# One core: attention steps with both packs of score products ahead of one pass of the values' products

**Profiler page.** The page is one execution under the profiler, slowest core; times in us unless marked ns, Lnnn a source line. Parts: engine busy times, 40 slices in busy tenths (PEclk is TensorE's granted clock), DMA queues, the critical chain, the costliest instruction groups (busy, mean ns, idle before and its releaser), DMA issues.

```text
span 1348.7 us, 23308 instructions
## 1 busy us (share of the span) xinstructions
PE 1049.2 (78%) x8682; PEld 594.6 (44%) x8682; DVE 876.2 (65%) x1810; ACT 736.7 (55%) x1461; POOL 441.5 (33%) x562
## 2 busy tenths in 40 slices
PE   3834765693699999999999999999999678655760
PEld 2533664583333434343434444344333337555660
DVE  6494521342889999899888998999999215232232
ACT  3311221251078998787868888898888333221320
POOL 2035436436145432212502323111111442346244
PEclk9755877897569999798989999999999559777775
DMA  5612314235200040000220001300000212132323
GB/s 197 195 50 80 96 52 111 63 96 185 102 25 9 25 164 2 33 1 1 95 95 22 12 2 48 142 31 3 2 1 1 63 43 87 44 106 63 100 63 107
DMA packets 87920, 88.25 MB, mean 65 GB/s; under 512 B 8445, under 2 KB 71040, under 8 KB 87682
## 3 DMA queue, kind: packets, MB, share of 16 engines
q1 hardware_dynamic: 79618, 69.96, 16.2%
q0 software_dynamic: 8192, 16.79, 4.2%
HBM read 44.46 MB, written 42.21 MB: 64 GB/s over the span
## 4 chain that ended last, share of the span: by engine, by line
PE 56%; DVE 18%; another core or an unknown queue 11%; issue 6%; ACT 5%; DMA 1%; POOL 1%; SPq 0%; POOLq 0%; DVEq 0%; ACTq 0%
PE acc L2024 17%; DVE mxp L1523 10%; PE six L1995 9%; PE six L1812 5%; PE misc L1995 5%; PE six L1823 3%; PE acc L1837 3%; ACT PB L1080 2%; PE six L1837 2%; PE six L1801 1%; PE six L1961 1%; PE six L2008 1%; POOL hbs L611 1%; PE six L1956 1%
## 5 line engine op out<-in xcount | busy, mean ns | idle before, releaser
L1523 DVE TENSOR_REDUCE mxp<-six 128x2 f32<-128x1024 f32 x512 | 595.5, 1216 | 67.7 <-PE six L2008 64.3
L1080 ACT ACTIVATE PB<-six 128x512 f32<-128x512 f32 x679 | 383.3, 598 | 92.9 <-PE six L1995 48.4
L2024 PE MATMUL acc<-PB,Vg 128*32 128x256 f32 x4096 | 347.1, 413 | 23.0 <-ACT SC L1067 14.9
L2008 PE MATMUL six<-K,Q 32*128 32x512 f32 x1024 | 270.9, 528 | 26.3 <-issue 13.4
L1995 PE MATMUL six<-Q,K 32*128 32x512 f32 x679 | 283.8, 521 | 1.5 <-issue 1.5
L1412 DVE TENSOR_SCALAR PB<-six 128x512 f32<-128x512 f32 x96 | 64.0, 668 | 274.9 <-PE six L1812 131.9
L1080 ACT ACTIVATE PB<-misc 128x512 f32<-128x512 f32 x345 | 206.2, 598 | 50.2 <-PE six L1995 23.1
L975 ACT ACTIVATE PB<-six 128x512 f32<-128x512 f32 x96 | 55.7, 580 | 300.0 <-remote 161.9
L1995 PE MATMUL misc<-Q,K 32*128 32x512 f32 x345 | 178.4, 517 | 10.5 <-ACT PB L1080 10.5
L1995 PEld LDWEIGHTS six<-Q,K 32*128 32x128 f32 x679 | 112.2, 191 | 152.1 <-ACT PB L1080 78.6
L605 POOL DMA_INDIRECT xs<-hbs,dest x128 | 123.7, 966 | 138.7 <-DVE dest L1385 102.0
(11 more groups left out here) (326 smaller groups left out, 1107.3 us busy)
## 6 DMA issues: line engine op xcount, KB each, us to landing
yd<-PB SPq DMA_DIRECT2D x40, 256.0 KB
kq<-parts SPq DMA_DIRECT2D x16, 512.0 KB, 3.1
K<-kq SPq DMA_DIRECT2D x16, 512.0 KB, 4.3
Q<-kq SPq DMA_DIRECT2D x16, 512.0 KB, 5.9
xs<-turned SPq DMA_DIRECT2D x4, 1472.0 KB, 12.5
K<-xs SPq DMA_DIRECT2D x20, 256.0 KB
Q<-xs SPq DMA_DIRECT2D x20, 256.0 KB
kq<-parts SPq DMA_DIRECT2D x16, 256.0 KB, 3.5
```

What stands on the lines that cost most here:

```text
L1080: act.activation(PB[:, s % 3, j, :], scores, ACT.Exp).then_inc(G_("act_taken"), 1)
L1523: dve.reduce_max(dst, taken_slot("max", s, i).rearrange("p (a n) -> p a n", a=2), AX.X).then_inc(G_("max_taken"), 1)
L2008: ins = pe.matmul(slot[:, c * BLK:(c + 1) * BLK], Q[rows, G % NG, t * P:(t + 1) * P], K[rows, G % NG, th * BLK:(th + 1) * BLK], start=True ...
L2024: ins = pe.matmul(acc[RB * j:RB * (j + 1), n], Vg[:, G % 2, t, j, :], PB[:, s % 3, j, n], start=(t == 0 and half == 0), stop=(t == TPB - 1 ...
```

**Old kernel.**

- time, median of 3 runs (lowest to highest): 1345.62 us (1341.12 to 1345.98)
- profiled execution, time / span: 1350.69 us / 1348.7 us
- PE matmul, busy / share of the span: 1049.2 us / 78%
- PE weight load: 594.6 us / 44%
- VectorE: 876.2 us / 65%
- ScalarE: 736.7 us / 55%
- GpSimd: 441.5 us / 33%
- granted TensorE clock, mean: 0.849
- values' products (L2024): 4096 records, 347.1 us busy, mean 413 ns
- maxima (L1523): 512 reductions, 595.5 us busy, mean 1216 ns

**Task.**

```python
q = jnp.einsum('bse,hde->bhsd', x, Wq) + bq[None, :, None, :]
k = jnp.einsum('bse,hde->bhsd', x, Wk) + bk[None, :, None, :]
v = jnp.einsum('bse,hde->bhsd', x, Wv) + bv[None, :, None, :]
scores = jnp.einsum('bhsd,bhtd->bhst', q, k) / jnp.sqrt(jnp.asarray(D, x.dtype))
w = jax.nn.softmax(scores, axis=-1)
o = jnp.einsum('bhst,bhtd->bhsd', w, v)
...
return o @ Wo.T + bo
```

**Change tried.** The helper for the values' products loses its halves: it multiplies all 512 columns in four matmuls where it used to make four matmuls of 256 columns, twice. In the loop of steps it stood between the two packs (first half, step s - 1) and ahead of the first pack (second half, step s - 2). Now both packs come first, and the values' products of step s - 1 follow them. The waits that the first half had stand ahead of the whole pass; what is computed is the same.

```diff
--- before.py
+++ after.py
@@ -2009,22 +2009,19 @@
                                     K[rows, G % NG, th * BLK:(th + 1) * BLK], start=True, stop=True)
                 ins.then_inc(G_("max_filled"), 1)
 
-            def times_values(s, half):
+            def times_values(s):
 
                 G, kk = divmod(s, STEPS)
                 t = kk % TPB
-                if half == 0:
-                    pe.wait_ge(*act_taken("exp", s, HG - 1))
-                    if kk == 0:
-                        pe.wait_ge(G_("vg_ready"), G + 1)
-                    if t == 0 and s:
-                        pe.wait_ge(G_("acc_stored"), s // 8)
-                n = slice(half * BLK // 2, (half + 1) * BLK // 2)
+                pe.wait_ge(*act_taken("exp", s, HG - 1))
+                if kk == 0:
+                    pe.wait_ge(G_("vg_ready"), G + 1)
+                if t == 0 and s:
+                    pe.wait_ge(G_("acc_stored"), s // 8)
                 for j in range(HG):
-                    ins = pe.matmul(acc[RB * j:RB * (j + 1), n], Vg[:, G % 2, t, j, :], PB[:, s % 3, j, n],
-                                    start=(t == 0 and half == 0), stop=(t == TPB - 1), skip_group_check=True)
-                if half:
-                    ins.then_inc(G_("pv_done"), 1)
+                    ins = pe.matmul(acc[RB * j:RB * (j + 1), :], Vg[:, G % 2, t, j, :], PB[:, s % 3, j, :],
+                                    start=(t == 0), stop=(t == TPB - 1), skip_group_check=True)
+                ins.then_inc(G_("pv_done"), 1)
 
             def fill_for_act(s):
                 task = act_task(s)
@@ -2078,8 +2075,6 @@
             first_pass(STEP0, 1)
             for s in range(STEP0, STEP1):
                 fill_for_act(s)
-                if s > 1:
-                    times_values(s - 2, 1)
                 if s >= 0:
                     scores(s, 3)
                 if s + 1 < STEP1 - AHEAD:
@@ -2087,19 +2082,17 @@
                 if 0 <= s + 1 < STEP1:
                     scores(s + 1, 0)
                 fill_for_max(s + 1)
-                if s > 0:
-                    times_values(s - 1, 0)
                 if 0 <= s + 1 < STEP1:
                     scores(s + 1, 1)
                 if s + 1 < STEP1 - AHEAD:
                     first_pass(s + 1, 1)
                 if 0 <= s + 1 < STEP1:
                     scores(s + 1, 2)
+                if s > 0:
+                    times_values(s - 1)
                 if s // STEPS == GROUPS - 1:
                     routed_late(s % STEPS)
-            times_values(STEP1 - 2, 1)
-            times_values(STEP1 - 1, 0)
-            times_values(STEP1 - 1, 1)
+            times_values(STEP1 - 1)
             pe.wait_ge(G_("max_taken"), len(DR))
             pe.wait_ge(G_("act_taken"), len(AR))
             experts(1)
```

**Outcome.** New time over old: 1.0509, so slower.

The changed kernel takes 1412.36 us (median of 10 runs, 1405.63 to 1437.37) against 1341.63 us (10 runs, 1337.42 to 1347.62) for the kernel before: a ratio of 1.0509, 95% interval 1.0478 to 1.0539. Between the medians lie 70.7 us, or 0.28 us for each of the 256 steps.

The account below looks back on a forecast made before the run. The prediction took a TensorE-ScalarE loop over three banks as the bound, VectorE close behind. A bare step's 0.44 us loss was cut to 0.24 us net; 256 x 0.24 = 61 us gave about 1407 us, range 1375 to 1440.

Parts of the forecast that it names:

- The way: Direction of the whole kernel's time: slower 0.91, same 0.04, faster 0.05.
- the mechanism: Attention steps: the three-bank loop stays, nothing fills its 1.19 us wait, and all 512 columns stand behind the second pack.
- The loss that it took for a mean step: Attention steps: 0.24 us a step taken as net loss, 256 x 0.24 = 61 us.
- the first reason: Attention steps: VectorE, busy 2.42 us a step, already holds many steps above 2.18 us, so not all pay 0.44 us.
- The bare step: Attention step without side tasks: 1.19 + 0.43 + 1.0 = 2.62 us instead of 2.18 us, 0.44 us longer.
- One pass: Values' products: one pass costs less than two halves of 0.56 to 0.57 us, 1.0 us by estimate.
- Side work: Attention steps: some outputs' transposes and the wait for the accumulator's copy hide in the new gaps; no separate size given.
- A lower clock: Granted clock, 1.00 from 900 to 1000 us: if more idle time lowers it, the time gets worse; no size given.
- The way to a faster kernel: Attention steps: loop does not bind, a step falls to VectorE's 2.42 us, about 36 us won, 1310 us; faster 0.05.

**Why the prediction was right.**

The forecast was 1407 us for a slower kernel; it took 1412.36 us, against 1341.63 us before. The way and the mechanism held. The loss that it took for a mean step was too small, and the first reason that it gave for it did not hold; that the number came so close is in part luck.

**The main cause.** Scores go in turn through three PSUM banks, so the last score of a step's second pack waits until ScalarE has emptied the bank of the first pack's first score, 1.18 us after that was issued. The old order ran half of the values' products in that wait and the other half in the wait behind the second pack; the new one leaves the first wait empty and puts 0.99 us of values behind the second pack. A bare step, one without side tasks, went from 2.18 to 2.59 us. The proof is the fourth bank: with one product of each first-pass pair left out to free it, the new order took 1494.32 us with three score banks and 1334.73 us with four, and a step fell to 2.20 us. The old order with the same products left out took 1361.82 and 1341.33 us. Only the combination of new order and three banks is slow. A part of these differences is clock; in 48 steps (128 to 175) in which the granted clock was 1.00 in all four, the new order costs 16.48 us with three banks (142.91 against 126.43 us) and 4.50 us with four (125.94 against 121.44 us). So the bank accounts for about three quarters of the loss, and 0.09 us a step is left that no run explains.

**The bare step, said to grow from 2.18 to 2.62 us: right.** It was built as 1.19 us from pack to pack, 0.43 us to the start of the values, and 1.0 us for one pass; the trace after has 1.18, 0.42 and 0.99 us.

**One pass said to cost less than two halves, 1.0 us: right in size, and not because the pass is wider.** Two halves of 256 columns put one behind the other took 1.00 us, as much as the one pass (0.99 us). What costs is each turn from score products to values and back: a half between packs takes 0.56 to 0.57 us, so 0.13 us is saved by turning once. The wide pass in the old place, between the packs, did not help: 1417.14 us, with the idle wait moved to the other end of the step.

**The net loss of 0.24 us a step was too small, and VectorE is not what held it down.** The forecast cut the bare loss of 0.44 us to 0.24 us because VectorE was said to hold many steps above 2.18 us already, and because side work was said to hide; the figure itself was taken and not worked out. In the 48 steps from 128 to 175, at a granted clock of 1.00 in both kernels, the mean step went from 2.64 to 2.98 us, 0.34 us more, and over 112 steps 0.33 us. VectorE's 2.42 us a step, on which the first reason rested, is a mean over bare steps and steps with side work; of 69 steps without side work among steps 128 to 238, 58 took 2.3 us or less before, so VectorE held few of them, and they lost 0.40 us on average. The 42 steps with side work lost 0.20 us. Over the whole of attention, its stretches at the lower clock included, the loss is 75.0 us in the profiled executions, 0.29 us a step, and by the medians 70.7 us, 0.28 us a step, where the forecast had 61 us. It also started from 1345.62 us, 4 us above the later median of the kernel before, which made up for a part.

**Side work was said to hide in the new gaps: only partly.** The wait of the values for the copy of the accumulator, 14.9 us between 400 and 1100 us before, does not show in the waits after. The outputs' transposes, which stand between the two packs, do not vanish. In the timeline after:

```profile
914.09 0.50 PE L1995 MATMUL six<-Q,K 32*128 32x512 f32 x1
...
914.57 0.63 PE L1961 MATMUL six<-cst,SC 128*128 128x128 f32 x4
...
915.95 0.50 PE L2008 MATMUL six<-K,Q 32*128 32x512 f32 x2 [0.33 <-DVE mxp L1523]
...
917.38 0.49 PE L1995 MATMUL misc<-Q,K 32*128 32x512 f32 x1
```

The step that holds them lasts from 914.09 to 917.38, 3.29 us, 0.7 us above a bare one of 2.59 us: the second pack's maxima wait for VectorE as well (915.95). Before, the step that starts at 912.76 and holds such transposes took 3.20 us, 1.0 us above its bare step of 2.18 us; a third of the cost is hidden. The 27 such steps at full clock took 2.8 to 5.0 us before and mostly 3.3 us after.

**A lower clock was named as a way to get worse: it was not the cause here, but it is a danger nearby.** With the wide pass between the packs the granted clock over attention was 0.94, against 0.92 before, and attention still took 58.9 us longer; the changed kernel had 0.91. In the changed kernel the clock falls in places, for instance here:

```profile
727.44 1.06 PE L2022 MATMUL acc<-PB,Vg 128*32 128x512 f32 x8
...
729.54 0.50 PE L2008 MATMUL six<-K,Q 32*128 32x512 f32 x2 [0.60 <-DVE mxp L1523]
...
730.67 0.63 PE L1961 MATMUL six<-cst,SC 128*128 128x128 f32 x4 [0.63 <-DVE mxp L1523]
...
732.64 1.94 PE L2022 MATMUL acc<-PB,Vg 128*32 128x512 f32 x8
```

The pass goes from 1.06 us to 1.94 us after a stretch in which packs were held by VectorE, with 0.60 and 0.63 us of idle time in the rows ahead. The kernel in the new order with one product of each first-pass pair left out and three banks had 0.85 over attention and paid for it: its 48 steps at full clock take as long as the changed kernel's (142.91 and 143.01 us), but at the lower level a bare step takes 4.06 us. The Trainium skill, TensorE: Matmul & The Clock Gate, section A second HAM failure mode: psum-queue depth-cycling, describes a kernel whose short pauses between groups of matmuls, from cycling through PSUM banks, make the clock swing between its two levels. The rows above show short pauses and then the fall, but no run isolated what sends the clock down.

**The way to a faster kernel, 1310 us if the loop did not bind,** did not come: the loop binds. The kernel in which it is taken away by the fourth bank, with two products a step fewer, took 1334.73 us, and its steps took 2.62 us on average (128 to 175), not VectorE's 2.42 us.

**What to carry to other kernels.**

Where products go through a ring of banks, find for each product which earlier one must have left its bank, and how long that takes; work of another kind that stands in between is not in the way but fills that wait. Before moving it, add up what is then left in each of the step's waits: a shorter busy time of the engine (347.1 to 298.0 us for the values' products here) says nothing if the wait it filled remains. If the work is to be put together, give the ring one more bank first; with four banks both orders took the same time within 0.5%, though at full clock a step of the new order was still 0.09 us longer.

**What the runs showed that was not expected.**

Taking two products of 512 columns out of a step that waits made the kernel in the new order 82 us slower by the medians (1412.36 to 1494.32 us) and did not change its steps at full clock (48 steps in 143.01 and 142.91 us): TensorE spent more of attention at the lower clock (0.85 against 0.91 granted). The same cut in the old order cost 21 us (1361.82 against 1340.63 us), again with the same steps at full clock (126.43 against 126.51 us). Why less work goes with a lower clock was not isolated.

The fourth bank shortens the old order's steps at full clock too, from 126.43 to 121.44 us for the 48 steps, 4% of them. With the products left out for it the kernel took 1341.33 us, no less than the kernel before (1340.63 us): its granted clock over attention was 0.90, against 0.92.

Two halves of the values' products in succession cost no more than one pass of their joint width (1.00 and 0.99 us), although they need twice the weight loads.
